# Scores on two 64-row tiles of the TensorE array, and the transposes of the probabilities as two 64x128 halves into two banks

**Profiler page.** One profiled execution on the slowest core, in us unless ns is written; L12 is line 12 of the kernel. 1 busy time (PEld: TensorE's weight loads), 2 busy tenths in 40 slices (PEclk: granted clock), 3 DMA queues, 4 the chain that ended last, 5 costly groups with the idle time before them and its releaser, 6 DMA issues.

```text
span 1489.1 us, 31901 instructions
## 1 busy us (share of the span) xinstructions
PE 1433.6 (96%) x9308; PEld 1095.8 (74%) x9308; DVE 1140.6 (77%) x3289; ACT 996.2 (67%) x2630; POOL 661.8 (44%) x1107
## 2 busy tenths in 40 slices
PE   4899999999999999999999999999999999979998
PEld 3677777777777777777777777777777777758777
DVE  6877777777777777777777777777777777868886
ACT  3677767777777777776777777777777676663333
POOL 3444444444445544444444444554444444432222
PEclk8999999999999999999999999999999999998999
DMA  7444433343344444443334334444444333300000
GB/s 191 105 106 105 101 86 86 86 104 81 84 99 104 104 104 104 104 104 87 86 84 103 84 84 97 104 104 104 104 104 104 89 86 67 69 1 8 15 15 22
DMA packets 61877, 129.37 MB, mean 87 GB/s; under 512 B 11088, under 2 KB 33296, under 8 KB 61840
## 3 DMA queue, kind: packets, MB, share of 16 engines
q1 hardware_dynamic: 57616, 126.82, 36.1%
q10 hardware_dynamic: 4224, 2.10, 0.5%
HBM read 9.87 MB, written 2.10 MB: 8 GB/s over the span
## 4 chain that ended last, share of the span: by engine, by line
PE 85%; DVE 8%; issue 2%; ACT 2%; DMA 1%; SPq 1%; POOL 1%; ACTq 0%; DVEq 0%; POOLq 0%
PE o_ps L997 19%; PE s_ps L958 17%; PE t_ps L971 16%; PE s_ps L960 15%; PE m_ps L1010 4%; PE m_ps L929 4%; DVE neg_max L702 3%; PE m_ps L936 2%; PE m_ps L938 1%; PE m_ps L937 1%; PE t_ps L1128 1%; PE t_ps L1118 1%; DVE probsT L750 1%; ACT probs L517 1%; DVE stats L657 1%
## 5 line engine op out<-in xcount | busy, mean ns | idle before, releaser
L702 DVE TENSOR_REDUCE neg_max<-s_ps 128x1 f32<-128x1024 f32 x512 | 625.4, 1221 | 296.9 <-PE s_ps L960 289.3
L423 POOL TENSOR_TENSOR probs<-probs,rden 128x128 f32<-128x128 f32 x512 | 206.2, 403 | 681.7 <-DVE rden L724 681.7
L532 ACT COPY probsT<-t_ps 128x512 f32<-128x512 f32 (+3 forms) x768 | 345.8, 487 | 196.4 <-PE t_ps L971 194.1
L958 PE MATMUL s_ps<-kh_stack,q_stack 128*128 128x512 f32 x1024 | 441.3, 431 | 12.4 <-ACT probs L519 8.9
L960 PE MATMUL s_ps<-kl_stack,q_stack 128*128 128x512 f32 x1024 | 404.1, 395 | 0.0
L517 ACT ACTIVATE probs<-s_ps,neg_max 128x128 f32<-128x128 f32 (+6 forms) x448 | 312.6, 698 | 121.8 <-DVE neg_max L702 119.3
L971 PE MATMUL t_ps<-ident,probs 128*128 128x128 f32 x2304 | 334.7, 272 | 1.3 <-ACT probsT L532 1.3
L971 PEld LDWEIGHTS t_ps<-ident,probs 128*128 128x128 f32 x2304 | 281.0, 141 | 65.0 <-issue 1.4
L426 POOL TENSOR_SCALAR probs<-probs,rden 128x128 f32<-128x128 f32 (+6 forms) x448 | 311.7, 696 | 0.0
L997 PE MATMUL o_ps<-probsT,v 128*64 128x256 f32 (+1 forms) x2688 | 305.4, 358 | 0.8 <-ACT probsT L532 0.8
L958 PEld LDWEIGHTS s_ps<-kh_stack,q_stack 128*128 128x128 f32 x1024 | 193.3, 189 | 93.8 <-ACT probs L519 30.5
(11 more groups left out here) (129 smaller groups left out, 1381.8 us busy)
## 6 DMA issues: line engine op xcount, KB each, us to landing
kh_stack<-k_high SPq DMA_DIRECT2D x128, 256.0 KB, 4.4
kl_stack<-k_low SPq DMA_DIRECT2D x128, 256.0 KB, 5.6
q_stack<-q_high SPq DMA_DIRECT2D x64, 256.0 KB, 3.5
q_stack<-q_low SPq DMA_DIRECT2D x64, 256.0 KB, 4.9
xcur<-xT SPq DMA_DIRECT2D x31, 512.0 KB, 3.1
wcur<-in_L_attn_Wkv SPq DMA_DIRECT2D x64, 64.0 KB, 3.0
stream<-in_L_attn_x SPq DMA_DIRECT2D x4, 512.0 KB, 5.9
wcur<-in_L_attn_Wq SPq DMA_DIRECT2D x32, 64.0 KB, 3.7
```

The costliest lines, as they stand in the source:

```text
L423: ins = nc.gpsimd.tensor_tensor(pr[:, 0:P], pr[:, 0:P], rden[:, s:s + 1].to_broadcast([P, P]), ALU.mult)
L532: nc.scalar.copy(buf[:, j0:j0 + k, tile_cols(t % 2)], t_ps[g % 2][:, 0:k * P].rearrange("p (j q) -> p j q", q=P))\
L702: nc.vector.tensor_reduce(neg_max[:, s:s + 1], s_ps[s % 2][:], AX.X, ALU.max, negate=True).then_inc(max_ready, 1)
L958: nc.tensor.matmul(s_ps[s % 2][:, half(c)], qs, kh_stack[parity][:, h, half(c)], start=True, stop=False)
```

**Timings so far.**

- time, median of 3: 1492.64 us (1492.4 to 1494.19)
- span of the profiled execution: 1489.1 us
- PE busy: 1433.6 us, 96%
- PE weight loads busy: 1095.8 us, 74%
- VectorE busy: 1140.6 us, 77%
- ScalarE busy: 996.2 us, 67%
- GpSimd busy: 661.8 us, 44%
- PE on the chain that ended last: 85%, of which o_ps 19%, s_ps 17% and 15%, t_ps 16%

**Computes.**

```python
q = (x @ Wq).reshape(B, N, H, Dh)            # x: layer norm of (4, 1024, 128), H = 16, Dh = 64
s = jnp.einsum('bhid,bhjd->bhij', q * scale, k)
gm = jnp.max(s, axis=-1, keepdims=True)      # over all 1024 keys, masked ones too
p = jnp.where(causal_mask, 0.0, jnp.exp(s - gm))
num = jnp.einsum('bhij,bhjd->bhid', p, v)
out = num / (jnp.sum(p, axis=-1, keepdims=True) + EPS)
```

**Change tried.** The scores are made with three products of 64 rows each (high queries with high keys, low queries with high keys, high queries with low keys); the first half of the keys is handled by the upper 64 rows of the array and the second half by the lower 64 rows. The DMAs that place queries and keys change to match, 16 a pair instead of 12. A transpose of a 128x128 block becomes two, of 64 rows of probabilities each, on the upper and the lower 64 rows of the array, into two banks; ScalarE copies each bank once a step. The transposes of a step now wait for the copies of the step before, and that wait and the one for scaled probabilities stand ahead of the third product of the scores.

```diff
-            def stack_q(m, parity):
-                for rows, part in ((0, q_high), (DH, q_low)):
-                    for h in range(2):
-                        sp.dma_start(q_stack[parity][rows:rows + DH, h, :].bitcast(F32),
-                                     part[h * DH:(h + 1) * DH, :].bitcast(F32)).then_inc(stacked, 16)
+            def place_q(m, parity):
+
+                for both, part in ((qh_both, q_high), (ql_both, q_low)):
+                    for c in range(2):
                         for h in range(2):
+                            sp.dma_start(both[parity][c * DH:(c + 1) * DH, h, :].bitcast(F32),
                                          part[h * DH:(h + 1) * DH, :].bitcast(F32)).then_inc(stacked, 16)
...
+            def place_k(m, parity):
+
+                for halves, part in ((kh_halves, k_high), (kl_halves, k_low)):
+                    for c in range(2):
+                        for h in range(2):
+                            sp.dma_start(halves[parity][c * DH:(c + 1) * DH, h, :].bitcast(F32),
+                                         part[h * DH:(h + 1) * DH, half(c)].bitcast(F32)).then_inc(stacked, 16)
...
                 at_least(sc, pv_done, n * TT + two - 1)
-                for j0 in range(0, t + 1, 4):
-                    k = min(4, t + 1 - j0)
-                    g = groups_before(u) + j0 // 4
-                    sc.wait_ge(t_ready, n * GROUPS + g + 1)
-                    nc.scalar.copy(buf[:, j0:j0 + k, tile_cols(t % 2)],
-                                   t_ps[g % 2][:, 0:k * P].rearrange("p (j q) -> p j q", q=P))\
-                        .then_inc(t_taken, 1)
+                sc.wait_ge(t_ready, n * STEPS + u + 1)
+                for r in range(2):
+                    first = t % 2 * P + r * DH
+                    last = nc.scalar.copy(buf[:, 0:t + 1, first:first + DH],
+                                          t_ps[r][:, 0:(t + 1) * DH].rearrange("p (j q) -> p j q", q=DH))
+                last.then_inc(t_taken, 1)
...
-                qs = q_stack[parity][:, h, tile_cols(t)]
-                for c in range(2):
-                    nc.tensor.matmul(s_ps[s % 2][:, half(c)], qs, kh_stack[parity][:, h, half(c)],
-                                     start=True, stop=False)
-                    last = nc.tensor.matmul(s_ps[s % 2][:, half(c)], qs, kl_stack[parity][:, h, half(c)],
-                                            start=False, stop=True)
+                products = ((qh_both, kh_halves), (ql_both, kh_halves), (qh_both, kl_halves))
+                for i, (queries, keys) in enumerate(products):
+                    if i == 2 and late:
+
+                        probs_ready(late[0], late[1])
+                    for c in range(2):
+                        rows = slice(c * DH, (c + 1) * DH)
+                        last = nc.tensor.matmul(s_ps[s % 2][:, half(c)], queries[parity][rows, h, tile_cols(t)],
+                                                keys[parity][rows, h, :], start=(i == 0), stop=(i == 2))
                 last.then_inc(s_ready, 1)
 
+            def probs_ready(n, u):
+                pe.wait_ge(scaled, n * STEPS + u + 1)
+                at_least(pe, t_taken, n * STEPS + u)
+
             def transposes(n, u):
-                pe.wait_ge(scaled, n * STEPS + u + 1)
                 t = u // 2
-                for j0 in range(0, t + 1, 4):
-                    g = groups_before(u) + j0 // 4
-                    at_least(pe, t_taken, n * GROUPS + g - 1)
-                    for j in range(j0, min(j0 + 4, t + 1)):
-                        last = nc.tensor.transpose(t_ps[g % 2][:, tile_cols(j - j0)],
-                                                   probs[u % P_SLOTS][:, tile_cols(j)], ident[:])
-                    last.then_inc(t_ready, 1)
+                for j in range(t + 1):
+                    for r in range(2):
+
+                        rows = slice(r * DH, (r + 1) * DH)
+                        last = nc.tensor.transpose(t_ps[r][:, j * DH:(j + 1) * DH],
+                                                   probs[u % P_SLOTS][rows, tile_cols(j)], ident[rows, rows])
+                last.then_inc(t_ready, 1)
```

More of the change, by code:

```diff
@@ L36 @@
 SPLITS = 4
-def groups_before(step):
-    return sum(1 if s // 2 < 4 else 2 for s in range(step))
-GROUPS = groups_before(STEPS)
 def at_least(eng, sem, value):
@@ L74, in build @@
     out_t = out.rearrange("b (t p) d -> p (b t) d", p=P)
-    STACK_DMAS = 12
+    STACK_DMAS = 16
     Wo_t = Wo.rearrange("(k p) d -> p k d", p=P)
@@ L121, in build @@
         k_high, k_low = sb("k_high", [P, N], F32R), sb("k_low", [P, N], F32R)
-        q_stack = [sb(f"q_stack{i}", [P, 2, N], F32R) for i in range(2)]
-        kh_stack = [sb(f"kh_stack{i}", [P, 2, N], F32R) for i in range(2)]
-        kl_stack = [sb(f"kl_stack{i}", [P, 2, N], F32R) for i in range(2)]
+        qh_both = [sb(f"qh_both{i}", [P, 2, N], F32R) for i in range(2)]
+        ql_both = [sb(f"ql_both{i}", [P, 2, N], F32R) for i in range(2)]
+        kh_halves = [sb(f"kh_halves{i}", [P, 2, HALF], F32R) for i in range(2)]
+        kl_halves = [sb(f"kl_halves{i}", [P, 2, HALF], F32R) for i in range(2)]
         v = [sb(f"v{i}", [P, TB, P]) for i in range(2)]
@@ L333, in place @@
                 return (m & (HP - 1)) * P, ((m >> 3) & (B - 1)) * N
-            def stack_q(m, parity):
-                for rows, part in ((0, q_high), (DH, q_low)):
-                    for h in range(2):
-                        sp.dma_start(q_stack[parity][rows:rows + DH, h, :].bitcast(F32),
-                                     part[h * DH:(h + 1) * DH, :].bitcast(F32)).then_inc(stacked, 16)
-            def stack_k(m, parity):
-                for stack, part in ((kh_stack, k_high), (kl_stack, k_low)):
-                    for rows in (0, DH):
+            def place_q(m, parity):
+                for both, part in ((qh_both, q_high), (ql_both, q_low)):
+                    for c in range(2):
                         for h in range(2):
-                            sp.dma_start(stack[parity][rows:rows + DH, h, :].bitcast(F32),
+                            sp.dma_start(both[parity][c * DH:(c + 1) * DH, h, :].bitcast(F32),
                                          part[h * DH:(h + 1) * DH, :].bitcast(F32)).then_inc(stacked, 16)
+            def place_k(m, parity):
[4 more added lines that the diff above has]
+                                         part[h * DH:(h + 1) * DH, half(c)].bitcast(F32)).then_inc(stacked, 16)
             def prepare_q(m, parity):
                 at_least(sp, low_ready, m * SPLITS + 2)
-                stack_q(m, parity)
+                place_q(m, parity)
             def prepare_k(m, parity):
                 at_least(sp, low_ready, m * SPLITS + SPLITS)
-                stack_k(m, parity)
+                place_k(m, parity)
             sp.wait_ge(xT_ready, 2)
@@ L508, in exps @@
                 t, slot = s // 2, s % P_SLOTS
[L510 to L513, removed]
+                at_least(sc, t_ready, n * STEPS + s - P_SLOTS + 1)
                 sc.wait_ge(max_ready, n * STEPS + s + 1)
@@ L948, in _, with scores_of @@
                 transpose_x(b)
-            def scores_of(n, parity, s):
+            def scores_of(n, parity, s, late):
                 t, h = s // 2, s % 2
@@ L986, in values @@
                 if part == 0:
-                    pe.wait_ge(t_taken, n * GROUPS + groups_before(4 * two + 4))
+                    pe.wait_ge(t_taken, n * STEPS + 4 * two + 4)
                     if two == 0:
@@ L1052, in pair @@
                 for s in range(STEPS):
+                    late = lagging(n, s, LAG_T, cur, prev)
                     if cur:
-                        scores_of(n, parity, s)
-                    late = lagging(n, s, LAG_T, cur, prev)
+                        scores_of(n, parity, s, late)
+                    elif late:
+                        probs_ready(late[0], late[1])
                     if late:
```

**Estimate beforehand.** The prediction took TensorE to bound the attention. From 1492 us it took 118 for the scores and added 58 for tile shape changes and 15 for handshakes: 1447 us, 8 times in 10 between 1390 and 1600 us.

**After the run.** New time over old: 1.0637, so slower.

The changed kernel takes 1589.39 us (median of 4, 1586.35 to 1591.54) beside 1493.41 us for the kernel before in the same runs: the ratio is 1.0637, with a 95% interval of 1.0622 to 1.0653. It is slower by 96 us, where 1447 us had been forecast.

The account below looks back on a forecast made before the run.

Parts of the forecast that it names:

- an allowance for the copies: Handshakes between TensorE and the copies, with both banks serving one step: the copies have slack, and 15 us was allowed.
- The scores: Score products on TensorE: three concurrent pairs replace four products, removing 0.23 us a step, about 118 us over 32 pairs.
- The transposes: Transposes on TensorE: bound by weight loads, 0.11 us a block; overlapping loads make two halves cost one block, no gain or loss.
- The case feared most: Transposes on TensorE: row-tile loads go one after the other, 0.11 us more a block, 2304 times, 250 us; time near 1690 us.
- The changes of the tile shape: Switches between 64-row and 128-row work on TensorE: 0.1 to 0.2 us each, 12 new a pair, 58 us in all.
- The forecast's first step: Attention: TensorE bounds it, busy 96% of the span and 85% of the chain, so stream changes count nearly in full.

**Why the prediction was wrong: a transfer that came too late.**

**The main cause.** The forecast of 1447 us summed TensorE's stream and an allowance for the copies, and had no term for the transfers: it put them at nothing without a reason. That is the step that made a gain into a loss. The change doubles the placement of the queries from four to eight transfers of 256 KB a pair, and the load of xcur for the pair after next is issued behind them in the same queue. It went out 8.89 us after the first query transfer instead of 5.44 us, and landed 4.9 us after its issue instead of 3.1 us (medians). Before, xcur had landed 1.7 us ahead of its use. It now lands 5.3 us later after the first query transfer (3.5 us in issue, 1.8 us in landing), which leaves some 3.5 us of waiting in each of 30 pairs. ScalarE waited 106.0 us in all ahead of the conversion of xcur, where it had waited 0.2 us. With the loads issued behind the first query transfer and nothing else altered, the changed kernel took 1457.38 us: 132 us less, and below the 1493 us of the kernel before. The same reordering in the kernel before left it at 1493.44 us. Four additional query transfers to device memory in the kernel before, with its TensorE untouched, made it slower too, 1515.52 us, though by 22 us only: there xcur landed 2.9 us after its issue and ScalarE waited 48.5 us. The slowdown is thus shown to come from the load of xcur that stands behind the query placement. That the longer placement is what makes it late is read from the queue and shown in sign by the last of these runs, not in size.

The Trainium skill (DMA: Bandwidth & Descriptors, Rules for kernel authors) says that transfers to disjoint halves of the partitions serialize on the same engines. The trace agrees in part: eight 64-row transfers kept the queue issuing for 6.5 us (788.51 to 791.48 + 3.48) and the share of the transfer engines was 1.01 from 792 to 796 us, while they were placed. That two of them exclude each other is not shown.

**How a late transfer became lost time.** The pairs show it. The issue of xcur marks one point of each pair in the changed kernel (start, us, what; below it two whole pairs with their length, the engines' busy us, the granted clock, the share of the transfer engines and GB/s):

```profile
840.62 0.52 SPq L322 DMA_DIRECT2D xcur<-xT  x1
882.65 0.53 SPq L322 DMA_DIRECT2D xcur<-xT  x1
925.94 0.52 SPq L322 DMA_DIRECT2D xcur<-xT  x1
```

```profile
797.40:840.62 43.22, 38.63 (x370) 26.34 (x368) 32.38 (x89) 29.68 (x86) 18.86 (x34) 0.96 0.38 89
840.62:882.65 42.03, 37.45 (x370) 25.47 (x372) 31.57 (x89) 29.85 (x86) 19.13 (x34) 1.00 0.40 92
```

and in the changed kernel with the early load:

```profile
832.19 0.53 SPq L322 DMA_DIRECT2D xcur<-xT  x1
871.31 0.53 SPq L322 DMA_DIRECT2D xcur<-xT  x1
910.49 0.53 SPq L322 DMA_DIRECT2D xcur<-xT  x1
```

A pair takes 39.1 to 39.2 us with the early load, and alternately 42.0 and 43.3 us without it here; over the whole attention most take 42.0 to 44.7 us, and three early ones 46.0 to 47.3 us. About 3 us of that is the wait itself: ScalarE stands, its copies are late, TensorE stands too. The other 1.3 us belongs to the pairs in which TensorE's granted clock fell after the stall: with the stall at 800 us it was 0.60 over 4 us and 0.96 over the pair, and after the stall at 844 us, in the next pair, it stayed at 1.00.

**The scores: right.** Six products of 64 rows were forecast to cost three spacings of 0.23 us instead of four. They do: pairs of products start 0.23 to 0.24 us apart.

**The transposes: mis-sized, and the reason given was wrong for the halves.** The forecast took a block to be bound by its weight load of 128 columns, 0.11 us, so that two halves would bring nothing. Two halves take 0.06 us. Each half still loads 128 columns, so on two row tiles two loads of 128 columns fit into 0.06 us, and 0.11 us for each load was no bound there. What halved with the time is the number of moving columns, 64 instead of 128, but the number of rows halved too, and which of them sets the time was not tried. Over 2304 blocks that is about 120 us of TensorE's stream that the forecast left out. Little of it reached the time: with the loads early, the kernel with 128x128 transposes took 1517.51 us and the one with halves 1457.38 us. That is 60 us, although the halves also save 16 changes of the tile shape a pair, about 80 us at the 0.16 us estimated below. The case feared most, two loads one after the other and a time near 1690 us, did not occur. The Trainium skill (TensorEngine Tiling (Array Packing), Key Properties) says that different tiles can load weights and multiply in parallel, and by that rule the traces agree.

**The changes of the tile shape: right in size.** The forecast used 0.15 us for each of 12 new ones a pair. The kernel with row-tiled scores, 128x128 transposes and early loads has 28 more of them a pair than the kernel before and took 1517.51 us beside 1493.4 us, though its scores are shorter by 118 us: 0.16 us each, estimated over 896 changes with all else that differs counted in. Single changes read from its timeline cost 0.10 to 0.18 us. That kernel shows that row tiles for the scores alone are a loss here. The same section of the Trainium skill says that changing the tiling mode drains TensorE. The longer distances at the changes agree with that; the traces do not show a drain as such.

**The waiting: put far too low.** The forecast's first step was that TensorE bounds the attention, so that a change of its stream counts nearly in full, and it allowed 15 us for the new handshake with the copies. Both failed. With xcur in time, TensorE's stream should be shorter by about 118 + 120 - 61 us (12 new changes of shape at 0.16 us, 32 pairs), that is 177 us by these estimates, and the time fell by 36 us. The other 141 us did not come through. From the page and the waits of the changed kernel with the early load:

```profile
PE 1331.3 (91%) x12636; PEld 937.8 (64%) x12636; DVE 1161.4 (80%) x3289; ACT 1014.6 (70%) x2886; POOL 660.0 (45%) x1107
...
PE s_ps L959 <- ACT probsT L528: 55.2, 114, 0.8
```

TensorE stood idle for 126 us of the span of 1457.3 us, where it had been idle for 55.5 us before. So about 70 us of the 141 us are seen as idle time, 55.2 us of it ahead of the scores for ScalarE's copies; in the kernel before such a wait was 1.3 us, ahead of the transposes. The other 70 us lie in time that the profile counts as busy, or in the estimates of the sum. TensorE is 55% of the chain there, VectorE 19% and ScalarE 16%, where they had 85%, 8% and 2% in the kernel before. So TensorE no longer bounds the attention alone, and a shorter stream is not paid in full. How the loss divides between the wait ahead of the third product and the loop of scores, row maximum and exponentials was not separated, and no kernel with the halves and without the new handshake was run. The handshake is thus a cost of unknown size; alone it does not make the kernel slower than before, as the 1457.38 us with it in full show.

That the forecast of 1447 us lies near the 1457 us of the kernel with the early load is partly chance: the gain of about 120 us from the transposes that it missed and the some 126 us of lost gain beyond its 15 us nearly cancel. What is left of the miss is the late transfer, 132 us.

**What to carry to other kernels.**

A change of the layout that an engine reads is also a change of the transfers that produce the layout: count them, find what stands behind them in the same queue, and compare its landing with the moment of its first use. Here 1.7 us of slack (xcur issued at 735.40 us, landing in 3.1 us, and read at 740.25 us in the kernel before) stood against 3.5 us of added issue. The slack could be read before the change was made, and so could nearly all of the other: four such transfers took 2.9 us to issue in the kernel before (729.96 to 732.84 us). Loads that nobody waits for yet still have a deadline, and they belong ahead of bulk placement where the slack is short: the same reordering gave 132 us in the changed kernel and nothing in the kernel before. And when one engine's stream is shortened, see who is second on the chain: here 177 us less of TensorE's stream, by estimate, gave 36 us.

**What the runs showed of the hardware that was not expected.**

- Half transposes (64 rows, 64 moving columns, 128 weight columns) follow each other at 0.029 us, two on different row tiles per 0.06 us, where whole ones needed 0.11 us. Both load 128 weight columns.
- The same late issue of one transfer (8.8 us after the first query transfer) led to a landing in 4.9 us in one kernel and 2.9 us in the other (medians), where four of the transfers ahead of it went to device memory and the share of the transfer engines was 0.77 instead of 1.07 from 796 to 800 us.
- A stall of TensorE of some 3 us was followed by 4 us at a granted clock of 0.60 in some pairs and left the clock at 1.00 in others of the same kernel (the stalls at 800 and 844 us).
- A change between 64-row and 128-row work cost TensorE 0.10 to 0.18 us, read one by one.
